# Expert products of a mixture-of-experts layer: one plain float32 product in place of three products of split operands

**Profiler page.** The page is one execution under the profiler, slowest core; times in us unless marked ns, Lnnn a source line. Parts: engine busy times, 40 slices in busy tenths (PEclk is TensorE's granted clock), DMA queues, the critical chain, the costliest instruction groups (busy, mean ns, idle before and its releaser), DMA issues.

```text
span 1441.4 us, 22742 instructions
## 1 busy us (share of the span) xinstructions
PE 1314.6 (91%) x6122; PEld 760.8 (53%) x6122; DVE 959.7 (67%) x1864; ACT 941.2 (65%) x1646; POOL 495.9 (34%) x644
## 2 busy tenths in 40 slices
PE   3679999998899999998899999998999999965997
PEld 2435444443456665664456665664456665533775
DVE  8478887888765666667766666668766666214786
ACT  2324666665567777774567777775577777852875
POOL 3011000000045565650055565650055655640222
PEclk8757999999899999999999999999999999995999
DMA  5821101102031210202031210203031211111222
GB/s 149 269 103 40 30 3 29 29 3 60 3 86 33 71 32 30 72 18 76 3 86 33 71 35 27 72 18 75 16 72 33 70 47 33 47 50 43 75 73 73
DMA packets 59083, 78.84 MB, mean 55 GB/s; under 512 B 8836, under 2 KB 41400, under 8 KB 58968
## 3 DMA queue, kind: packets, MB, share of 16 engines
q1 hardware_dynamic: 58968, 77.50, 19.1%
HBM read 58.46 MB, written 18.49 MB: 53 GB/s over the span
## 4 chain that ended last, share of the span: by engine, by line
PE 48%; issue 23%; POOL 12%; DVE 10%; DMA 3%; ACT 2%; SPq 1%; POOLq 0%; DVEq 0%; ACTq 0%
PE ps L485 13%; PE ps L527 11%; PE ps L547 10%; POOL mid_lo L1218 6%; DVE mxp L849 5%; POOL accT L1202 3%; PE ps L495 3%; PE ps L497 3%; PE ps L496 3%; POOL qk_lo L249 1%; SPq L407 1%; POOL qk_hi L248 1%; DMA k_dram<-qk_lo 1%; PE ps L614 1%; PE ps L645 1%
## 5 line engine op out<-in xcount | busy, mean ns | idle before, releaser
L849 DVE TENSOR_REDUCE mxp<-ps 128x1 f32<-128x512 f32 x1024 | 669.5, 685 | 294.0 <-PE ps L485 288.2
L743 ACT ACTIVATE probs<-ps 128x512 f32<-128x512 f32 x1024 | 571.6, 601 | 333.3 <-PE ps L547 330.4
L485 PE MATMUL ps<-K,Q 128*128 128x512 f32 x1024 | 463.5, 459 | 33.4 <-DVE mxp L849 27.6
L547 PE MATMUL ps<-Q,K 128*128 128x512 f32 x1024 | 412.2, 404 | 2.6 <-ACT probs L743 2.6
L485 PEld LDWEIGHTS ps<-K,Q 128*128 128x128 f32 x1024 | 199.4, 195 | 329.1 <-DVE mxp L849 233.3
L1218 POOL TENSOR_TENSOR mid_lo<-x_all,mid_hi 128x512 fp32r<-128x512 f32 x192 | 247.6, 1290 | 285.1 <-ACT x_all L734 282.9
L527 PE MATMUL ps<-probs,V 128*32 128x512 f32 x2048 | 278.5, 620 | 3.0 <-DVE oT L885 1.8
L547 PEld LDWEIGHTS ps<-Q,K 128*128 128x128 f32 x1024 | 196.4, 192 | 48.6 <-ACT probs L743 17.7
L734 ACT ACTIVATE mid_hi<-ps,b1T 128x512 fp32r<-128x512 f32 x192 | 132.3, 689 | 15.7 <-PE ps L497 0.3
L734 ACT ACTIVATE x_all<-ps,b1T 128x512 f32<-128x512 f32 x192 | 131.0, 682 | 0.0
L1202 POOL TENSOR_TENSOR accT<-accT,x_all 128x512 f32<-128x512 f32 x64 | 86.1, 1345 | 103.0 <-DVE x_all L879 103.0
(11 more groups left out here) (191 smaller groups left out, 1025.3 us busy)
## 6 DMA issues: line engine op xcount, KB each, us to landing
w_raw<-in_L_ffn_W SPq DMA_DIRECT2D x68, 256.0 KB, 3.2
x_all<-route_dram SPq DMA_DIRECT2D x33, 512.0 KB, 4.6
Q<-q_dram SPq DMA_DIRECT2D x64, 104.0 KB
K<-k_dram SPq DMA_DIRECT2D x64, 104.0 KB
q_dram<-qk_hi SPq DMA_DIRECT2D x8, 512.0 KB, 4.7
k_dram<-qk_hi SPq DMA_DIRECT2D x8, 512.0 KB, 6.0
o_dram<-oT SPq DMA_DIRECT2D x128, 18.0 KB
x_all<-in_L_attn_x SPq DMA_DIRECT2D x4, 512.0 KB, 6.7
```

Source lines behind the costliest of these rows:

```text
L485: mm(bank(to), Q[p][:, P * nt:P * (nt + 1)], K[p][:, j, HALF * mh:HALF * (mh + 1)], start=True, stop=True).then_inc(sig("max_scores"), 1)
L547: mm(bank(b_bank(s)), K[p][:, j, P * mt:P * (mt + 1)], Q[p][:, HALF * half:HALF * (half + 1)], start=True, stop=True).then_inc(sig("scores ...
L743: act_fn(probs[:, s % 8, :], bank(b_bank(s)), ACT.Exp).then_inc(sig("exps"), 1)
L849: red(mxp[:, nt, mh, j:j + 1], bank(at), X, ALU.max).then_inc(sig("maxed"), 1)
```

**Old kernel.**

| what | value |
|---|---|
| median of the runs | 1444.8 us |
| span of the profiled execution | 1441.4 us |
| TensorE busy | 1314.6 us, 91% |
| VectorE, ScalarE, GpSimd busy | 959.7, 941.2 and 495.9 us |
| chain that ended last, by engine | TensorE 48%, issue 23%, GpSimd 12%, VectorE 10% |
| window 560 to 640 us (experts beside attention) | TensorE busy 79.61 us of 80, granted clock 1.00; ScalarE 62.07, VectorE 51.32, GpSimd 47.76 |
| window 1336 to 1430 us (tail), instructions on PSUM | TensorE busy 87.49 us of 94, ScalarE 73.88 |
| products on split operands (L495, L496, L497) | 512 of each |

**Reference program.**

```python
h = x @ W_in + b_in                      # 4096 tokens x 128
t = h.reshape(B * S, -1)
logits = t @ W_gate + b_gate
probs = jax.nn.softmax(logits, axis=-1)
topv, topi = jax.lax.top_k(probs, TOP_K)
...
mid = jax.nn.relu(jnp.einsum('nd,edh->neh', t, W1) + b1)     # 8 experts, 128 -> 512
eout = jnp.einsum('neh,ehd->ned', mid, W2) + b2              # 512 -> 128
moe_out = jnp.einsum('ne,ned->nd', route, eout)
out = moe_out.reshape(B, S, -1) @ W_out + b_out
```

**Modification.** Each expert product becomes one matmul on the raw float32 weights and float32 tokens or relu outputs. The split of the weights, of the tokens and of the relu outputs goes, and ScalarE writes one relu. The weight buffers are reloaded when the last "down" product of their expert is done, where they were reloaded when they had been split. One more load of expert 1 stands at the end of each sequence's experts.

```diff
-            def in_parts(to, w, w_other, x, x_other, start, stop):
-                mm(to, w, x, start=start, stop=False)
-                mm(to, w_other, x, start=False, stop=False)
-                return mm(to, w, x_other, start=False, stop=stop)
...
             def expert_up(q, to, fi, depth=1):
                 u, th, c = q // 8, q // 4 % 2, q % 4
                 if q % 8 == 0:
-                    pe.wait_ge(sig(f"w_split{u}"), fi + 1 + u)
+                    pe.wait_ge(sig(f"w_loaded{u}"), fi * 32 + 32)
                 pe.wait_ge(sig("relus"), fi * UNITS + q + 2 - depth)
-                w, tok = slice(P * c, P * (c + 1)), slice(HALF * th, HALF * (th + 1))
-                in_parts(bank(to), w_hi[:, u, w], w_lo[:, u, w], t_hi[:, tok], t_lo[:, tok], True, True).then_inc(sig("w1_done"), 1)
+                mm(bank(to), w_raw[u][:, P * c:P * (c + 1)], t_sb[:, HALF * th:HALF * (th + 1)],
+                   start=True, stop=True).then_inc(sig("w1_done"), 1)
...
-                pe.wait_ge(sig("mid_split"), fi * UNITS + q + 1)
+                pe.wait_ge(sig("relus"), fi * UNITS + q + 1 + CREDIT["relus"])
...
-                in_parts(bank(to), w_hi[:, u, w], w_lo[:, u, w], hi[:, q % depth, :], lo[:, q % depth, :], c == 0, c == CH - 1).then_inc(sig("w2_done"), 1)
+                mm(bank(to), w_raw[u][:, DM + C * c:DM + C * (c + 1)], hidden[:, q % depth, :],
+                   start=c == 0, stop=c == CH - 1).then_inc(sig("w2_done"), 1)
...
-                for dst in slots:
-                    m = act_fn(dst[:, q % depth, :], bank(at), ACT.Relu, bias=bias)
-                m.then_inc(sig("relus"), 1)
+                act_fn(hidden[:, q % depth, :], bank(at), ACT.Relu, bias=bias).then_inc(sig("relus"), 1)
...
-                        pool.wait_ge(sig("relus"), fi * UNITS + u % UNITS + 2)
-                        sub(mid_lo[:, u % 2, :], mid[:, u % 2, :], mid_hi[:, u % 2, :].bitcast(F32), ALU.subtract).then_inc(sig("mid_split"), 1)
...
+            def used(e, b):
+                sp.wait_ge(sig("w2_done"), b * ALL_UNITS + (e + 1) * (UNITS // 2) + CREDIT["w2_done"])
```

More of the change, by code:

```diff
@@ L45 @@
 ALL_UNITS = NG * UNITS
-PIECES = 4
 TAIL = 4
@@ L73 @@
 S = dict(load=0, invert=10, heads=18, project=20, residual=22, moments=24, variances=26, root=27, norm=29,
-         turn=31, modulate=33, w_in=35, t=37, t_low=39, logits=41, shift=43, exps=44, probs=45, first=46,
+         turn=31, modulate=33, w_in=35, t=37, logits=41, shift=43, exps=44, probs=45, first=46,
          second=48, weights=50, turn_route=53, route_rows=54, store_route=55, mix_b2=56, start_sums=58)
@@ L85 @@
 UP_EVERY = 3
-CREDIT = {"exps": 8, "w2_done": 2, "pv_done": 2, "o_moved": 1, "relus": 1, "w_split1": 1, "moe_taken": 1, "moe_added": 2, "x_turned": 1, "lo_ready": 1, "v_kept": 1, "qk_stored": 1, "wout_done": 1, "stored": 1, "o_stored0": 1, "o_stored1": 1}
+CREDIT = {"exps": 8, "w2_done": 2, "pv_done": 2, "o_moved": 1, "relus": 1, "moe_taken": 1, "moe_added": 2, "x_turned": 1, "lo_ready": 1, "v_kept": 1, "qk_stored": 1, "wout_done": 1, "stored": 1, "o_stored0": 1, "o_stored1": 1}
 class Chain:
@@ L172, in build @@
         eps_col = sb("eps_col", [P, 1]); qk_scale = sb("qk_scale", [P, 2]); credit = sb("credit", [P, len(CREDIT) + 1])
-        pool_wait = sb("pool_wait", [P, 1])
         x_all = sb("x_all", [P, B * NT, C]); v_all = sb("v_all", [P, NI, NT, GH * HD])
@@ L204, in build @@
         w_raw = [sb(f"w_raw{i}", [P, DM + CH * C]) for i in range(2)]
-        w_hi, w_lo = qk_hi, qk_lo
         b1s = [sb(f"b1s{i}", [P, 2, CH]) for i in range(2)]
-        mid_hi = sb("mid_hi", [P, 2, HALF], F32R); mid_lo = sb("mid_lo", [P, 2, HALF], F32R)
+        mid = sb("mid", [P, 2, HALF])
         x_space = x_all[:, :, :].rearrange("p t c -> p (t c)")
@@ L212, in build @@
         weighted = x_space[:, 2 * N:3 * N].rearrange("p (i n) -> p i n", i=2)
-        mid = x_space[:, 3 * N:4 * N].rearrange("p (i n) -> p i n", i=2)
-        tail_hi, tail_lo = (K[0][:, 2 * i:2 * i + 2, :].rearrange("p a (b n) -> p (a b) n", n=HALF) for i in range(2))
         tail_mid = probs[:, 0:TAIL, :]
@@ L223, in build @@
         st2 = sb("st2", [P, NT, 6]); mv2 = sb("mv2", [P, NT, 2]); sd2 = sb("sd2", [P, NT])
-        t_raw = oc
-        t_hi = sb("t_hi", [P, N], F32R); t_lo = sb("t_lo", [P, N], F32R)
+        t_sb = sb("t_sb", [P, N])
         lg = sb("lg", [P, NT, E]); pr = sb("pr", [P, NT, E]); g0 = sb("g0", [P, NT, E])
@@ L242, in tiles @@
             return ps[:, i, :].rearrange("p (t c) -> p t c", c=P)
[L244 to L251, removed]
         def over_experts(t):
@@ L352, in main @@
                         step, per = (g - 1) * STEPS + s, UP_EVERY * UNITS // 2
-                        if step % per == per // 2:
-                            e = step // per + 2
-                            sp.wait_ge(sig(f"w_split{e % 2}"), b * NG + e // 2 + (e % 2))
+                        if step % per == 4 and step > per:
+                            e = step // per + 1
+                            used(e - 2, b)
                             load_expert(e % E, e % 2)
@@ L445, in batch @@
                     main(b * NG + (NG + g), g % 2, "ffn", g, b, last and g == NG - 1)
+                used(E - 1, b)
+                load_expert(1, 1)
                 finish(b)
@@ L453, in _ @@
             load_route(0, B - 1)
-            with sp.Fori(0, NG) as g:
+            with sp.Fori(0, NG - 1) as g:
                 fi = g + (NI - NG)
@@ L457, in _ @@
                 sp.dma_start(route_bc[1], row(route_dram[g * 2 + 1], P)).then_inc(sig("route_loaded1"), 16)
[L459 to L462, removed]
+                used(g * 2, B - 1)
+                load_expert(g * 2 + 2, 0)
                 sp.wait_ge(sig("moe_taken"), fi * 4 + 3)
-                sp.dma_start(route_bc[0], row(route_dram[(g * 2 + 2) % E], P)).then_inc(sig("route_loaded0"), 16)
+                sp.dma_start(route_bc[0], row(route_dram[g * 2 + 2], P)).then_inc(sig("route_loaded0"), 16)
+                used(g * 2 + 1, B - 1)
+                load_expert(g * 2 + 3, 1)
+            sp.wait_ge(sig("moe_taken"), (NI - 1) * 4 + 1)
+            sp.dma_start(route_bc[1], row(route_dram[E - 1], P)).then_inc(sig("route_loaded1"), 16)
             finish(B - 1)
-            sp.wait_ge(sig("route_loaded0"), (NI + 1) * 16)
+            sp.wait_ge(sig("route_loaded0"), NI * 16)
             sp.wait_ge(sig("stored"), B * 16 + 1)
-            sp.wait_ge(sig("w_loaded0"), 32 * (NI + 1))
-            sp.wait_ge(sig("w_loaded1"), 32 * (NI + 1))
+            sp.wait_ge(sig("w_loaded0"), 32 * NI)
+            sp.wait_ge(sig("w_loaded1"), 32 * NI)
             sp.wait_ge(sig("qk_loaded"), 128 * NI)
@@ L501, in expert_up, with expert_down @@
                 if q % 8 == 0:
-                    pe.wait_ge(sig(f"w_split{u}"), fi + 1 + u)
+                    pe.wait_ge(sig(f"w_loaded{u}"), fi * 32 + 32)
                 pe.wait_ge(sig("relus"), fi * UNITS + q + 2 - depth)
-                w, tok = slice(P * c, P * (c + 1)), slice(HALF * th, HALF * (th + 1))
-                in_parts(bank(to), w_hi[:, u, w], w_lo[:, u, w], t_hi[:, tok], t_lo[:, tok], True, True).then_inc(sig("w1_done"), 1)
-            def expert_down(q, fi, to=6, hi=mid_hi, lo=mid_lo, depth=2, sums=1):
+                mm(bank(to), w_raw[u][:, P * c:P * (c + 1)], t_sb[:, HALF * th:HALF * (th + 1)],
+                   start=True, stop=True).then_inc(sig("w1_done"), 1)
+            def expert_down(q, fi, to=6, hidden=mid, depth=2, sums=1):
                 u, th, c = q // 8, q // 4 % 2, q % 4
-                pe.wait_ge(sig("mid_split"), fi * UNITS + q + 1)
+                pe.wait_ge(sig("relus"), fi * UNITS + q + 1 + CREDIT["relus"])
                 if c == 0:
                     pe.wait_ge(sig("moe_taken"), fi * 4 + q // 4 + 2 - sums)
-                w = slice(DM + C * c, DM + C * (c + 1))
-                in_parts(bank(to), w_hi[:, u, w], w_lo[:, u, w], hi[:, q % depth, :], lo[:, q % depth, :], c == 0, c == CH - 1).then_inc(sig("w2_done"), 1)
+                mm(bank(to), w_raw[u][:, DM + C * c:DM + C * (c + 1)], hidden[:, q % depth, :],
+                   start=c == 0, stop=c == CH - 1).then_inc(sig("w2_done"), 1)
             def main(it, p, kind, g, b, final=False):
@@ L567, in main @@
                     pe.wait_ge(sig("moe_started"), b * 2 + 2)
-                    pe.wait_ge(sig("t_split"), b * 2 + 2)
                 if kind == "ffn" and g == NG - 1:
@@ L596, in post @@
                 if s == S["logits"]:
-                    pe.wait_ge(sig("t_hi_ready"), b * 2 + 2)
+                    pe.wait_ge(sig("t_ready"), b * 2 + 2)
                     for t in range(NT):
-                        m = mm(ps[:, 5, E * t:E * (t + 1)], t_raw[:, P * t:P * (t + 1)], wgate[:, :], start=True, stop=True)
+                        m = mm(ps[:, 5, E * t:E * (t + 1)], t_sb[:, P * t:P * (t + 1)], wgate[:, :], start=True, stop=True)
                     m.then_inc(sig("logits"), 1)
@@ L711, in _ @@
```

(29 more changed lines are left out.)

**After the run.** The kernel now needs 3.3% more time.

The kernel after takes 1490.59 us (1487.97 and 1493.21 in two runs) against 1444.8 us: a ratio of 1.0333, 95% interval 1.0296 to 1.037, or 46 us more. The direction was as predicted. The size was not: 1573 us was forecast, with 1525 us as the lower bound.

A forecast was written before the change was run, and what follows sets the result against it. The prediction took TensorE to bound the kernel, so its time per product counts. Its terms, 65 + 22 + 58 - 5 - 8 - 2 = +130 us, led to 1573 us, with a range of 1525 to 1605 us.

The forecast's parts named there:

- What bounds the kernel: Where the change acts: TensorE bounds the kernel, busy for 79.61 of 80 us in the expert window.
- The time of a product: Each of 512 expert products goes from 0.69 to 0.86 us: +65 us beside attention, +22 us in the tail.
- The edges between the two kinds of product: Beside attention: about 0.2 us for each of 288 new plain float32 stretches among float32r products, +58 us.
- What the removed work gives back: Waits that go: 5 us in the tail, 8 us on VectorE's maxima beside attention, 2 us for the token split.
- the splits lie off the path: In the expert window: relu, splits and hand-offs are off the path, as products waited only 0.5 us for GpSimd's split.
- The other side: Hand-offs set the pace: dropping the second relu saves up to 170 us, about 1275 us; chance of faster by over 2%: 0.03.

The follow-up runs named there:

- run 128: Not a follow-up run: in the kernel before, VectorE's four small operations on the row maxima (L861 to L864) are executed 128 times.

**Why the direction was right and the size wrong.**

The main cause of the slower kernel is TensorE's time for an expert product. One plain float32 product of 128 x 128 weights and 512 columns occupies it for 0.86 us; the three float32r products it replaces take 0.70 us together (0.23 us from start to start). 512 products make +82 us, and with everything else as in the kernel after but three float32r products (on stand-in weights) in place of each plain one the kernel took 1409.5 us, 81 us less than the 1490.6 of the kernel after. Against this stand 34 us that the kernel gains because VectorE, GpSimd and ScalarE no longer split and round. The Trainium skill, page "FP8 and Floating Point Precision", section TensorE Precision Notes, says that true float32 makes four passes through the array. The trace comes near it: 0.86 us is 3.7 times the 0.23 us of one float32r product of the same shape.

- **What bounds the kernel.** Predicted: TensorE, both beside attention and in the tail. Right: in an iteration of the kernel after it is busy for 84.70 of 84.70 us, and with the product time of before put back 61 us went from the nine iterations and 21 us from the tail.
- **The time of a product.** Predicted +0.17 us each, 65 + 22 = 87 us. Right but for some 5 us: 81 us by the run, 61.3 + 21.1 = 82.4 us by the traces, or 0.16 us each. It had to be read from distances between starts; by mean durations (two records of 593 ns against three of 397 ns) one would expect no loss.
- **The edges between the two kinds of product, +58 us.** This step failed. The 0.2 us was read at the value products, which were the only plain float32 stretches beside attention, and given to their precision. In the kernel after, a plain product of full width between score products takes 0.86 us and not more: 0.23 into it and 1.09 us to the second start behind it, of which 0.23 are the score product's. With three float32r products in place of each plain one, the products for the row maxima took the same time in the nine iterations (149.2 us against 149.1), and so did all the rest but the expert products themselves (285.4 us in both): no edge was left to gain there, where 58 us had been forecast. The value products keep their edge even next to another plain product (0.95 us in place of 0.86 before it). So it is theirs and not the precision's. They differ from the others in that they use 32 weight columns at a time in four column groups; whether this makes the edge wasn't tried.
- **What the removed work gives back, -15 us.** This term was mis-sized, and the step under it failed that the splits lie off the path. Predicted were 5 us in the tail, 8 us of waits on the maxima and 2 us for the token split. With three float32r products kept and only the splits and the second relu away the kernel took 1409.5 us: 34 us less than before. The profiled executions of the two differ by 30 us, 19 in the nine iterations and 11 in the tail. They had been put off the path because TensorE had waited only 0.5 us for the split on GpSimd. Beside attention they cost time by way of VectorE instead: when GpSimd was given one subtraction for each unit again, whose result nobody waits for, the nine iterations took 9 us more (710.8 us in place of 701.6). The second relu, put back alone, took 5 us there. Some 5 of the 19 us stay without a run of their own. In the tail the second relu, put back, changed nothing (90.6 us against 90.8), so the 11 us fall to the splits on VectorE. The trace of the kernel before shows them: 14 times TensorE was held up by 0.4 to 1.1 us until such a split had ended, 10.4 us in all. One of them:

```profile
1357.66 0.69 DVE L1152 TENSOR_TENSOR K<-probs,K 128x512 fp32r<-128x512 f32 x1 [2.78 <-ACT probs L734]
1358.49 0.50 PE L495 MATMUL ps<-K,qk_hi 128*128 128x512 f32 x1 [0.76 <-DVE K L1152]
```

The 5 us had been got by setting the time of all 64 units, 89 us, against a window of 94 us, but from first to last product the tail takes 102.1 us. Besides the 10.4 us, some 2.4 us of this come from its first 13 matmuls, most of them 0.43 us apart in place of 0.23, at a granted clock of 0.50 (window 1329 to 1334 us), the lower of the two levels (1.2 GHz). Without splits the tail takes 90.8 us.

- **The other side.** That hand-offs through ScalarE set the pace was given at most 3 chances in 100, with 1275 us. It didn't hold: with ScalarE's second relu put back the three-product kernel took 1415.9 us in place of 1409.5.

The sum in the prediction's terms, as measured: +81 us for the products, 0 for the edges, -34 us given back, 47 us in all, where +130 had been forecast: 58 us of the 83 too many are the edges, 19 what is given back and 6 the products. (The forecast's own terms add up to 1575 us; 1573 was put down.) That 47 meets the measured 46 is no further test, as the same runs stand on both sides. The other order shows that the terms share some time: with plain products and all splits and both relus kept the kernel took 1507.8 us, 64 more than before and not 81, because the longer products fill some of the waits, and taking splits and second relu away then brings 17 us and not 34.

**What to carry to other kernels.**

Before a float32r split is traded for plain float32, compare start-to-start distances at full clock, not durations: here one plain product (0.86 us) replaced three float32r products (0.70 us) on an engine with almost no idle time. When an edge cost is read at one kind of instruction, ask what else is special about it (its width, its place in the array) before it is multiplied by hundreds. And spread long products between the ones that feed another engine: with each down product moved right behind the next up product, so that plain products stood in pairs, this kernel took 1528.7 us, 38 more than with single ones, and 32 of them went to the products whose maxima VectorE takes and their waits.

**What the runs showed of the hardware.**

A running GpSimd instruction holds up VectorE's small operations on on-chip memory, though no semaphore joins them. In the kernel before, GpSimd and then VectorE:

```profile
872.48 1.30 POOL L1218 TENSOR_TENSOR mid_lo<-x_all,mid_hi 128x512 fp32r<-128x512 f32 x1 [0.33 <-ACT x_all L734]
873.74 1.26 POOL L1202 TENSOR_TENSOR accT<-accT,x_all 128x512 f32<-128x512 f32 x1
```

```profile
872.45 0.17 DVE L862 TENSOR_TENSOR mrow<-beta_g,mxb 128x16 f32<-128x16 f32 x1
872.66 1.16 DVE L863 CAST mparts<-mrow 128x16 fp32r<-128x16 f32 x1
873.85 1.18 DVE L864 TENSOR_TENSOR mparts<-mrow,mparts 128x16 fp32r<-128x16 f32 x1
```

Both long operations of 128x16 end within 0.04 us of the end of a GpSimd instruction (873.78 and 875.00 us); alone they take 0.17 us. TensorE then waits 1.76 us for a maximum:

```profile
875.69 0.50 PE L485 MATMUL ps<-K,Q 128*128 128x512 f32 x1 [1.76 <-DVE mxp L849]
```

It is a pattern: in this kernel the four small operations on the row maxima (L861 to L864) run 128 times, 22 of them take longer than 0.2 us, and each of these ends 0.03 us behind a GpSimd instruction that was running when it began; the others take 0.17 to 0.18 us. With three float32r products kept and no splits the mean of the cast falls from 318 to 175 ns. With a subtraction on GpSimd that nobody waits for added to that kernel, it is 371 ns and the nine iterations with experts take 9 us more. The reductions that read PSUM keep their mean of 685 or 686 ns in all of these kernels. The Trainium skill, page "SBUF — State Buffer", section SBUF: two separate sides, describes a port pair that VectorE and GpSimd share as an exclusive lock: it names, among others, a VectorE operation with two inputs in SBUF against a GpSimd operation that reads SBUF, and whichever starts first keeps the pair for its whole instruction. The rows above agree: the operation with two inputs at 873.85 us is held until the GpSimd instruction that began 0.11 us before it has ended.

That two precisions of full-width products alternate at no cost that shows (0.23 us into and out of a plain one), while the value products have an edge of about 0.1 us on each side, was not expected either.
